# One attention routine for three attentions: zeroed query heads in place of block-diagonal keys

## The edit

The self, masked and cross attention run one routine. The queries are kept twice, once with the odd heads zeroed and once with the even ones, so that a 32-row tile of the array that holds two heads gives the scores of one; the block-diagonal keys go. A unit's four heads lie in one 32-row tile, and two units alternate. The self attention takes the folded row sums, the 32-column value tiles and a fourth score bank from the context routine; its rotary factors are put on the keys once, by GpSimd. The value bias moves into the output bias through one product ahead of the loop. The input statistics start after each quarter of the load.

```diff
-    def scores(u):                                   # self, one unit
-        keys = kbd[:, (u // 2) % KB, half * UH:(half + 1) * UH, :]
-        pe.matmul(bank[:, 0:UH * KL], identb[:, :], causal[:, :, :], start=True, stop=False, skip_group_check=True)
-        pe.matmul(view[0:GS, :, 0:GS], qT[:, c, t * S:t * S + GS], keys[:, :, 0:GS], ...)
-        mm = pe.matmul(view[GS:S, :, :], qT[:, c, t * S + GS:(t + 1) * S], keys[:, :, GS:KS], ...)
...
-    def scores_pair(r, u):                           # masked and cross, two units
-        tile = [slice(i * ROWS, (i + 1) * ROWS) for i in range(2)]
-        for part in range(2):
-            for w, rows_of in zip(pair, tile):
-                mm = pe.matmul(wide.bank(w)[:, part * 2 * S:(part + 1) * 2 * S], qT[rows_of, c, t * S:(t + 1) * S],
-                               kbd[rows_of, (u // 2) % KB, 2 * part:2 * part + 2, :], ...)
+    def scores_pair(r, u):                           # all three
+        pair = [(w, wide.bank(w), slice(w % 4 * 2 * HD, (w % 4 + 1) * 2 * HD)) for w in (u, u + 1)]
+        if own:
+            for w, bank, tile in pair:
+                pe.matmul(bank[:, 0:UH * KU], identb[:, :], causal[:, :, :], start=True, stop=False, skip_group_check=True)
+        if masked:
+            for w, bank, tile in pair:
+                pe.matmul(bank[:, :], onesb[tile, :], bc(fill[tile, t, :, :], [2 * HD, UH, S]), ...)
+        for j in range(UH):
+            c, e = j // 2, j % 2
+            for w, bank, tile in pair:
+                if own:
+                    pe.matmul(bank[0:GS, j * KU:j * KU + GS], qT[tile, e, c, t * S:t * S + GS], kT[tile, c, t, 0:GS], ...)
+                    mm = pe.matmul(bank[GS:S, j * KU:(j + 1) * KU], qT[tile, e, c, t * S + GS:(t + 1) * S], kT[tile, c, t, GS:KS], ...)
+                else:
+                    mm = pe.matmul(bank[:, j * S:(j + 1) * S], qT[tile, e, c, t * S:(t + 1) * S], kT[tile, c, t, :], ...)
...
 def values(r, u):
-    for j in range(UH):
-        mm = pe.matmul(out.bank(t)[j * 2 * HD:(j + 1) * 2 * HD, c * P:(c + 1) * P],
-                       v[:, t, c, j, half * HD:half * HD + 2 * HD], pT[:, u % SL, j * P:(j + 1) * P], ...)
+    n = S // VG                                      # VG is 2 for self, 1 else
+    for i in range(VG):
+        for j in range(UH):
+            mm = pe.matmul(out.bank(t)[j * 2 * HD:(j + 1) * 2 * HD, c * P + i * n:c * P + (i + 1) * n],
+                           v[:, t, i, c * UH + j, half * HD:half * HD + 2 * HD], pT[:, u % SL, j * P + i * n:j * P + (i + 1) * n], ...)
...
 # self, the value projection: local and cluster rows alternate
+    for k in range(CH):
+        for at, n, first, col in ((0, GS, 0, 0), (S, NC, GS, 0)):
+            pe.matmul(bank[first:first + n, col:col + D], xT[:, k, t, at:at + n], wv[:, k, :], ...)
+    for k in range(CH):
+        mm = pe.matmul(bank[0:GS, D:2 * D], xT[:, k, t, GS:S], wv[:, k, :], ...)
...
 # GpSimd, per step s
-    if s % 2 == 0 and 2 <= s <= 2 * KB:
-        late_keys(r, KB + s // 2 - 1)
+    if every(s, 8) is not None:
+        spread_recips(r, every(s, 8))
     if 0 <= s - 1 < UNITS:
         fold_halves(r, s - 1)
         if (s - 1) % 2 == 1:
             fold_quarters(r, s - 1)
-    if s >= 8 and (s - 8) % 4 == 0 and (s - 8) // 4 < G:
-        spread_recips(r, (s - 8) // 4)
     if more and 0 <= s - 9 < G:
         add_bias(r, s - 9)
-    if more and 0 <= s - 19 < KB:
-        early_keys(r, s - 19)
+    if more and s == 21:
+        rotate_keys(r)
...
 # ScalarE, masked and cross queries
+    for e in range(2):
+        done = act.activation(qT[:, e, c, :], wide.bank(job)[:, :], ACT.Identity, scale=qmask[:, e:e + 1],
+                              bias=bq[:, 2 * c + e:2 * c + e + 1] if biased else 0.0)
...
 # ScalarE, the exponentials: self too takes one per head, with the maximum as bias
+    ex = act.activation(sc[:, u % SL, h, :], wide.bank(u)[:, h * KU:(h + 1) * KU], ACT.Exp, bias=mx[:, u % SL, h:h + 1])
...
 # the load phase, VectorE
-    dve.wait_ge(x_loaded.sem, 64)
-    for b in range(B):
-        dve.bn_stats(raw[:, b, :], st.x[:, b * D:(b + 1) * D]).then_inc(stats_ready.sem, 1)
+    for q in range(PARTS):
+        dve.wait_ge(x_loaded[q].sem, 16)
+        for b in range(q * n, (q + 1) * n):
+            dve.bn_stats(raw[:, b, :], st.x[:, b * D:(b + 1) * D]).then_inc(stats_ready.sem, 1)
...
```

More of the change, by code:

```diff
@@ L221, in __init__ @@
         if self.biased:
-            self.bq, self.bk = region.take(CH), region.take(CH)
-            self.bv, self.bo = region.take(D), region.take(D)
+            self.bq, self.bk = region.take(CH if self.own else 2 * CH), region.take(CH)
+            self.bv, self.bo = region.take(CH), region.take(D)
         if self.own:
             self.assign = region.take(CH, GS)
-            self.rot_q = region.take(S)
-            self.spread = region.take(HH, KS)
+            self.rot_q = region.take(2, S)
+            self.rot_k = region.take(KS)
             self.causal = region.take(UH, KL, dt=BF16)
@@ L230, in __init__ @@
         else:
-            self.spread = region.take(UH)
+            self.qmask = region.take(2)
             self.parts = region.take(1)
@@ L251, in fetch @@
         else:
-            eng.dma_start(self.spread[:, :], io["heads"]).then_inc(done, 16)
+            eng.dma_start(self.qmask[:, :], io["qmask"]).then_inc(done, 16)
             if self.kind == "masked":
@@ L326, in load_phase @@
     with ExitStack() as ctx:
-        x_loaded = Tally(nc, "ld_x_loaded", 0)
+        PARTS = 4
+        n = B // PARTS
+        x_loaded = [Tally(nc, f"ld_x_loaded{q}", 0) for q in range(PARTS)]
         const_loaded = Tally(nc, "ld_const_loaded", 0)
@@ L364, in _ @@
             pool.memset(mhalf[:, :], -0.5).then_inc(half_ready.sem, 1)
[L365 to L370, removed]
+            for q in range(PARTS):
+                part = slice(q * n, (q + 1) * n)
+                pool.wait_ge(aggr_ready.sem, (q + 1) * n)
+                pool.tensor_copy(st.mean[0][:, part], mv[:, part, 0])
+                pool.tensor_scalar(var[:, part], mv[:, part, 1], EPS, None, ALU.add).then_inc(var_ready.sem, 1)
+                pool.wait_ge(var_ready.sem, 2 * q + 1)
+                pool.wait_ge(half_ready.sem, 1)
+                pool.tensor_tensor(st.rstd[0][:, part], var[:, part], mhalf[:, part], ALU.pow).then_inc(var_ready.sem, 1)
 def attention_phase(nc, st, io, ident, name, kind, weights, following):
@@ L377, in attention_phase @@
     biased = kind != "cross"
+    masked = kind == "masked"
     KC = KS if own else S
     KU = KL if own else S
-    VR = KL if own else S
     VG = 2 if own else 1
@@ L450, in attention_phase @@
[L450 to L497, removed]
-                job = ("kT", c, t // 2) if own else ("kT", c)
-                pool.wait_ge(wide.drained(job), wide.full(turn, job))
-                pool.wait_ge(*scored)
-                pool.tensor_tensor(kbd[:, j % KB, :, :], bc(kT[:, c, t, :][:, None, :], [P, KH, KC]),
-                                   table, ALU.mult).then_inc(ready.sem, 1)
-            def prepare_rows(r):
-                if biased:
-                    for t in range(G):
-                        pool.wait_ge(xn_ready.sem, xn_ready.at(r, t + 1))
-                        pool.tensor_tensor(st.x[:, seq(r + 1, t)], st.x[:, seq(r + 1, t)], bo[:, :], ALU.add).then_inc(xb_ready.sem, 1)
-            def prepare_keys(r):
-                for j in range(KB):
-                    u = 2 * (j + KB) + 1
-                    keys(r, j, (wide.filled(u), wide.full(r, u)), kbd_early)
-            def attend(r, more):
-                for j in range(KB, 2 * G):
-                    u = 2 * (j - KB) + 1
-                    keys(r - 1, j, (wide.filled(u), wide.full(r, u)), kbd_late)
-                if more:
-                    prepare_rows(r)
-                for t in range(G):
-                    if t == 2 and more:
-                        prepare_keys(r)
-                    rows.store(pool, r, t)
-                rows.store_stats(pool, r)
-            prepare_rows(0)
-            prepare_keys(0)
-            with pool.Fori(1, GROUPS, 1) as r:
-                attend(r, True)
-            attend(GROUPS, False)
@@ L1084, in attend @@
                             fold_quarters(r, s - 1)
-                    if s >= 8 and (s - 8) % 4 == 0 and (s - 8) // 4 < G:
-                        spread_recips(r, (s - 8) // 4)
                     if more and 0 <= s - 9 < G:
                         add_bias(r, s - 9)
-                    if more and 0 <= s - 19 < KB:
-                        early_keys(r, s - 19)
-                    if s >= 13 and (s - 13) % 4 == 0 and (s - 13) // 4 < G:
-                        rows.store(pool, r, (s - 13) // 4)
+                    if more and s == 21:
+                        rotate_keys(r)
+                    if every(s, 13) is not None:
+                        rows.store(pool, r, every(s, 13))
                 rows.store_stats(pool, r)
+            if biased:
```

(101 more changed lines are left out.)

712 lines of the change are left out of this document (195 added, 517 removed).

## The program it belongs to

```python
# self: two groups of 64 queries; each sees its own 64 keys (causal), the second also 32 cluster keys
qr, kcr, klr = rotary(q), rotary(clustered k), rotary(k)
p = softmax(concat([qr @ kcr, qr @ klr]) * scale with masks)
y = (p_c @ v_c + p_l @ v_l) @ w_proj.T + b_proj
# masked and cross: 128 queries against 128 context rows
scores = where(mask, (q @ Wq.T + bq) @ (k @ Wk.T + bk).T / sqrt(16), -1e8)   # cross: no mask, no bias
out = (softmax(scores) @ (k @ Wv.T + bv)) @ Wo.T + bo
```

## Where the time went without the edit

| what | before |
|---|---|
| time, median of 3 runs | 3211.93 us (3211.18 to 3218.74) |
| the profiled execution: its time, its span | 3199.8 us, 3198.0 us |
| PE, PEld busy | 2548.5 us (80%), 1651.2 us (52%) |
| DVE, ACT, POOL busy | 1671.9 us (52%), 1016.3 us (32%), 1207.8 us (38%) |
| mean granted TensorE clock | 0.884 |
| the three attentions, about | 70 to 605 us, 605 to 1045 us, 2200 to 2600 us |

### One profiled run, no edit

How to read it: one execution, slowest core, us unless ns; L and a number is a source line. 1 busy time by engine, 2 the same in 40 slices (tenths; PEclk the granted TensorE clock), 3 DMA queues, 4 the chain that set the end, 5 groups by cost and what they waited for, 6 DMA issues and landing times. The chain is left out here.

```text
span 3198.0 us, 50325 instructions
## 1 busy us (share of the span) xinstructions
PE 2548.5 (80%) x15166; PEld 1651.2 (52%) x15167; DVE 1671.9 (52%) x3722; ACT 1016.3 (32%) x2356; POOL 1207.8 (38%) x1393
## 2 busy tenths in 40 slices
PE   3999999788885556889989878868878850499997
PEld 1555555465553333566666656545555540266665
DVE  3666656566666888455555544545555525122222
ACT  0222222345453444233233221215454610122222
POOL 2443344457674223222232211125565604322222
PEclk9999999999997778888788889989999855699999
DMA  3000000100000000100000000000000083222222
GB/s 98 1 0 0 0 0 0 56 15 8 15 7 17 0 0 0 35 0 0 0 0 0 0 14 0 0 8 14 13 7 13 0 279 110 64 46 44 46 45 36
DMA packets 69210, 79.31 MB, mean 25 GB/s; under 512 B 7456, under 2 KB 64032, under 8 KB 69152
## 3 DMA queue, kind: packets, MB, share of 16 engines
q1 hardware_dynamic: 49088, 54.27, 5.6%
q0 software_dynamic: 13296, 17.77, 3.4%
q10 hardware_dynamic: 6768, 6.56, 0.6%
HBM read 47.11 MB, written 31.46 MB: 25 GB/s over the span
## 5 line engine op out<-in xcount | busy, mean ns | idle before, releaser
L2627 POOL DMA_INDIRECT out<-tile_result,tile_home x71 | 110.5, 1556 | 326.1 <-DVE tile_result L2729 321.1
L501 POOL TENSOR_TENSOR self_kbd<-self_kT,weights_even 128x1280 f32<-128x1280 f32 x64 | 184.1, 2895 | 112.0 <-ACT self_kT L745 93.5
L1785 POOL TENSOR_TENSOR perf_f<-perf_f,perf_floor 128x512 f32<-128x512 f32 x128 | 132.9, 1038 | 222.1 <-ACT perf_f L1957 222.1
L1281 ACT ACTIVATE mask_sc<-mask_wide_bank,mask_mx 128x128 f32<-128x128 f32 x512 | 147.7, 435 | 80.6 <-DVE mask_mx L1354 80.3
L2704 DVE TENSOR_TENSOR tile_y<-tile_silu,tile_up_bank 128x512 f32<-128x512 f32 x71 | 48.9, 688 | 230.0 <-PE tile_up_bank L2652 230.0
L1281 ACT ACTIVATE cross_sc<-cross_wide_bank,cross_mx 128x128 f32<-128x128 f32 x512 | 148.0, 416 | 48.1 <-DVE cross_mx L1354 47.2
L1849 PE MATMUL perf_wide_bank<-weights_odd,perf_qk 128*128 128x512 f32 x256 | 158.1, 716 | 3.4 <-DVE perf_f L2018 2.7
L1957 ACT ACTIVATE perf_f<-perf_f 128x512 f32<-128x512 f32 x128 | 80.6, 630 | 231.5 <-DVE perf_f L2018 231.5
L2652 PE MATMUL tile_gate_bank<-moe_w,tile_xT 128*128 x284 | 135.5, 600 | 0.3 <-issue 0.3
L2668 PE MATMUL tile_res_bank<-moe_w,tile_yT 128*128 x568 | 134.2, 379 | 0.0
L2014 DVE TENSOR_REDUCE perf_mx<-perf_wide_bank 128x8 f32<-128x512 f32 x128 | 87.9, 686 | 88.5 <-PE perf_wide_bank L1849 86.9
(11 more groups left out here) (357 smaller groups left out, 6247.4 us busy)
## 6 DMA issues: line engine op xcount, KB each, us to landing
slot_x<-moe_unused SPq DMA_DIRECT2D x1, 9159.0 KB, 45.7
tile_rows<-slot_x SPq DMA_DIRECT2D x71, 129.0 KB, 2.1
moe_w<-in_moe_w SPq DMA_DIRECT2D x8, 1024.0 KB, 14.4
stream<-in_x SPq DMA_DIRECT2D x4, 1024.0 KB, 14.8
mask_cin<-in_ctx SPq DMA_DIRECT2D x8, 512.0 KB, 3.8
cross_cin<-in_ctx SPq DMA_DIRECT2D x8, 512.0 KB, 3.8
out<-stream ACTq DMA_DIRECT2D x1, 4096.0 KB, 21.6
moe_w<-in_moe_w SPq DMA_DIRECT2D x8, 512.0 KB, 12.3
```

What stands on the lines that cost most here:

```text
L501: pool.tensor_tensor(kbd[:, j % KB, :, :], bc(kT[:, c, t, :][:, None, :], [P, KH, KC]), table, ALU.mult).then_inc(ready.sem, 1)
L1281: ex = act.activation(sc[:, u % SL, h, :], wide.bank(u)[:, h * S:(h + 1) * S], ACT.Exp, bias=mx[:, u % SL, h:h + 1])
L1785: pool.tensor_tensor(flat, flat, bc(floor[:, :], [P, HH * NF]), ALU.add).then_inc(f_ready.sem, 1)
L2627: pool.indirect_dma_start(out, bass.IndirectOffsetOnAxis(home[:, t.slot:t.slot + 1], 0), res[:, t.slot, :], None, compute_op=ALU.add).then ...
```

## Expected

TensorE sets the pace in the first attention, busy 395.26 of 420 us. Gains of 100 + 20 - 15 + 30 + 12 = 147 us give 3065 us, range 2965 to 3150.

## Measured

The kernel now needs 2.7% less time.

The changed kernel takes 3127.32 us (median of 4, 3124.60 to 3131.35) against 3212.19 us: ratio 0.9733, 95% interval 0.9715 to 0.9750. The forecast of 3065 us (2965 to 3150) had the direction; it expected 147 us less, and 85 us less were measured. The profiled executions differ by 68 us only (3198.0 against 3129.6 us of span): the one of before was shorter than any of the four timed runs of its kernel, and the one of after was the longest of its four.

The account below looks back on a forecast made before the run.

Parts of the forecast that it names:

- the scores of the self attention: Self attention: 32 short records replace all but the causal table, saving 1.6 us on each of 64 pairs, about 100 us.
- The load with statistics by quarters: Load: loads by quarters hide most of the statistics, part of VectorE's 27.04 busy us in the first 80: 12 us.
- TensorE's wait for the spread reciprocals: Masked and cross attentions: 25.8 us of waiting in 300 us should shrink; 15 us taken from each attention, GpSimd's saving included.
- values and projections: Self attention: value products and projections packed the same way as the scores add some 20 us of gain.
- a pair of units of scores: Self attention: two units of scores cost 3.6 us before, by busy time over count, and 2.0 us after.
- the longer chain of row sums: Self attention: some 15 us of the gain come back as waits on this chain.
- the multiplications that make the block-diagonal keys: Masked and cross attentions: GpSimd loses this work, 1.05 us x 64, within the 15 us taken from each.
- The strongest way to the other side: 32-row tiles do not overlap: self scores save about 10 us, each context attention pays 73 us; near 3310 us; slower 0.08.

## Looking back

### Why the prediction was right in direction and too large

The kernel became faster because of what was forecast: TensorE's score and value products in the self attention got cheaper, its waits in the other two attentions went, and the first work starts earlier. It gained 85 us and not the 147 forecast, mainly because the scores of the self attention had less to give (56 us, not 100) and because new idle times put TensorE at half clock.

In the self attention the score and value products, cut to small tiles of the array, overlap: at full clock two units of scores take 1.25 us in place of 2.12, and over the phase a value record takes 24 ns (48.4 us over 2048) in place of 40 (72.3 over 1792, in 70 to 560 us). When the scores were ordered so that neighbours share a row tile, the self attention took 37.7 us more and the kernel 3301 us. The load with statistics by quarters lets the first normalisation start at 31.2 us in place of 44.8: 13.6 us against 12.

In the masked and cross attentions TensorE's wait for the spread reciprocals fell from 36.8 and 28.7 us to 0.4 each, and the two gained 33 us against 30 forecast. That the sums agree is in part luck. The halves are 24.3 and 9.1 us, where 15 each were forecast; 65 us of this wait went, but TensorE's idle time fell by 58 us only, and its busy time rose by 25 us, at a lower clock (0.91 to 0.89 and to 0.86).

Both terms that failed lie in the self attention, which gained 30 us where 105 were forecast: 100 from the scores, 20 from values and projections, less 15 for waits.

The first is a term that was mis-sized. The forecast took a pair of units of scores before as 3.6 us, by dividing the busy time of each of its three groups by the count and adding. Such a quotient is what one instruction costs only where no other group runs beside it. Here two of the groups ran at once in different columns of the array, so time was counted twice; from start to start of a unit the timeline has 1.06 us, 2.12 a pair. The pair after was put too high as well, at 2.0 us against 1.25 measured (42 ns a record against 26). The two errors cancel in part, which is luck: the gain at full clock was 0.87 us on 64 pairs, 56 us, in place of 1.6 us and 100. Values and projections came out near the 20 us forecast, but not as meant: the value products gave 34 us ((40 - 24) ns x 2048), and the value projection, counted on the saving side, cost 9 more (a group's four sequences took 11.4 us before and 12.5 after, in 8 groups).

The second is a term that the forecast put at nothing: the clock. It put the longer chain of row sums down as 15 us of waits, and as waits it is near that: TensorE's idle time in the self attention grew by 20.5 us. But the two waits around the start of a group, which grew from 0.55 and 0.49 us to 1.91 and 1.18 in the groups shown, were followed by some 10 us at half clock. By the mean granted clock, half-clock time in the self attention went from 56 us (2 x 0.05 x 560.6) to 138 us (2 x 0.13 x 530.7); work done there takes twice as long, so the 82 us more cost up to 41 us. That the idle is the cause was shown by giving TensorE useless products in just this idle time in all three attentions: the clock rose from 0.87, 0.89 and 0.86 to 0.95, 0.97 and 0.99, and the kernel took 3048 us, 79 less than the changed one (76 by the ratios to the kernel before), with more work. The same products in the middle of a group left the clock at 0.87 to 0.89, and the kernel took 3211 us. The Trainium skill, "TensorE: Matmul & The Clock Gate", section "HAM oscillation — how this bites in real kernels", tells of a kernel in which waits between bursts of matmuls make each burst begin at the lower clock; the trace agrees that half clock follows such waits (0.50 from 272 to 276 us, behind 1.91 and 1.18 us of idle), but here the first two pairs of units still ran at full clock (1.00 from 264 to 268 us).

The balance for the self attention: at full clock 56 us from the scores and 34 from the values, less 9 for the projection, are 81. TensorE's busy time fell by 50.4 us only (515.93 to 465.52), so 31 us went to half clock, by difference and within the 41 that it could cost. The 20.5 us more of idle leave the 30 measured.

On GpSimd the forecast named the multiplications that make the block-diagonal keys. They have a part in the wait for the reciprocals, but the smaller one. With those multiplications put back as useless work the kernel took 3128.9 us and TensorE's wait was 3.8 and 1.8 us in the masked and cross attention; with the reciprocals spread behind the folds again it took 3139.9, with waits of 13.0 and 6.4; with both 3167.5, with waits of 16.5 and 10.3. With both, the first spreading of a group in the masked attention begins 13.2 us behind the group's first transposes, as it did before (10.4 to 11.1 in the changed kernel). So the new order, ahead of the folds, and the shorter list together explain GpSimd's lag; that the wait does not come back to 36.8 and 28.7 us goes with TensorE being later itself, at half clock.

The strongest way to the other side, that 32-row tiles do not overlap, did not happen. With the alternation taken away each context attention took 58 to 60 us more, against 73 forecast, but the self attention only 37.7 us more, against some 90; there two column tiles still lie side by side, which was not tried apart. That this kernel's 3301 us lie next to the 3310 forecast for that case is luck.

### What to carry to other kernels

Busy times of groups of matmuls may overlap each other; before adding them, look at two successive rounds on the timeline and take start to start (2.12 us here, where adding gave 3.6). When a change shortens TensorE's work and lengthens the chain that feeds it, look at the idle it leaves between bursts: here 3 us of idle were followed by some 10 us at half clock, and it is worth reordering, or even filling, that gap first. On an engine whose list is worked off in order, work that another engine waits for belongs ahead of work that only keeps up: moved behind GpSimd's folds, the spreading alone brought back 13.0 and 6.4 us of TensorE's waits.

### What the runs showed of the hardware that was not expected

- Two waits of 1.91 and 1.18 us, with 3.6 us of output and score products between them, were followed by half clock on TensorE for about 10 us, though its records filled the time again (4.00 of 4.00 us busy at a clock of 0.50 from 272 to 276 us). With products in the waits the fall did not come.
- More work can be less time: the kernel with useless products in the waits took 3048 us, against 3127 without.
- The granted clock moves in code that did not change. The Performer phase, with the same 2304 or 2305 matmuls, took 573.6 us at a clock of 0.85 before, 584.0 at 0.83 in the changed kernel and 596.6 at 0.80 in the one with useless products in the waits. The self attention of the changed kernel took 530.7 us, and 522.6 in the kernel that only has the multiplications of keys back in the other two attentions. Such a swing, up to 23 us, is as large as a phase's gain, so one profile of each kernel does not settle a phase to better than that.
- Row tiles that alternate hide a good part of each other: 74 ns a record of 128 columns against 127 over the masked attention, or 61 against 96 at full clock (0.98 and 1.53 us for 16). The Trainium skill, "TensorEngine Tiling (Array Packing)", section "Key Properties", says that different tiles can load and multiply in parallel; the trace agrees, and shows that the order of issue decides how much they do.
